# A new order within each slot for five instruction queues of a four-layer graph network kernel

## The chip, the cores and the metric

The kernel runs on one core of a Trainium2 chip. The metric is device time in microseconds of one execution; the kernel before was timed in three runs and profiled in one more. The engines are named as in the profile: PE is TensorE's matmul stream, DVE is VectorE, ACT is ScalarE, POOL is GpSimd, and SP is SyncE, whose queue issues all DMAs. Each engine runs its own list of instructions strictly in order, and waits on semaphores that other engines raise.

## What is computed

For 128 graphs of 128 nodes with 128 features (`x`, `adj`), four graph layers follow one another, each with a residual and a LayerNorm:

```python
x = layernorm(x + L0(x, adj))        # logmap0, adj @ x, expmap0, project: norms, artanh, tanh
x = layernorm(x + L1(x, adj))        # GRU, 5 layers, below
x = layernorm(x + L2(x, adj))        # degree-normalised adj @ (x W^T + b)
x = layernorm(x + L3(x, adj))        # layernorm, relu(adj @ h @ W_rel + b + h @ W_root), + x

A = (adj != 0)
for l in range(5):                   # L1
    m = h @ weight[l]
    agg = A^T m
    r = sigmoid(W_ir agg + W_hr h + b); z = sigmoid(W_iz agg + W_hz h + b)
    n = tanh(W_in agg + b_in + r * (W_hn h + b_hn))
    h = (1 - z) * n + z * h
```

The operands of the GRU matmuls are split into a high and a low f16 part, three matmuls for each product.

## The kernel before

The 128 graphs are taken in 8 batches of 16 (`BG`), each batch in 4 groups of 4 graphs (`G`, `C`), so that a group's features are a 128x512 tile. The GRU of one batch is 5 layers times 4 groups: 20 **slots** (`S`), numbered t = 0 to 19, and slot t does the gates of group t % 4 in layer t // 4. Every engine's program is `slot(b, t)`, called by `run` for batches -1 to 9: -1 to 1 unrolled, 2 to 5 as a hardware loop over whole batches, the rest unrolled. Batch -1 has no gates and only prepares batch 0; batches 8 and 9 only finish.

Into each slot the stages around the GRU are laid. What belongs before the GRU (constants `PRE_...`) is done for batch b + 1, and what belongs after it (`POST_...`) for batch b - 1. A constant gives the slot of group 0, and groups 1 to 3 follow in the next three slots (`due`); stages of all four groups at once are `due_batch`. **What order the pieces have inside a slot is the order of the `for` blocks in the code of each engine**, and there is no scheduler.

The gates of slot t go like this. PE: `p_r` (6 matmuls), the part of `p_n` that reads h (3), the aggregation `p_agg` of the next slot, then stages, then `p_z` (6) and the part of `p_n` that reads the aggregate (3). ACT: sigmoid into `r_s` (L560), `agg_hi` of the next slot (L564), stages, sigmoid on `p_z` (L601), `hs_st` = h in f16 (L606), tanh into `c_s` (L617). DVE: `p_n` = (`p_n` + bias) * `r_s` (L728), `p_z` * `d_s` (L733) and `h_st` (L737) of the slot before, `agg_lo` of the next (L751), then stages. POOL: `d_s` = h - `c_s` of the slot before (L449), stages, the low part of `hs_st` (L516). SP: a transposing DMA `hs_st` to `n_st` for the aggregation three slots on, and the loads, copies and stores. PE can do the second part of `p_n` only after L728 and can finish `p_r` of the next slot only after L751.

The stages that the prediction speaks of, with their slots: norm of x (`PRE_NORM` 2, POOL pow L455), artanh series (`PRE_ART_SERIES` 5, DVE), its logarithm (`PRE_ART_LN` 6, ACT L630) and end (`PRE_ART_END` 6, DVE L877 and L718), ball norm (`PRE_BALL_NORM` 9, POOL pow L496), ball end (`PRE_BALL_END` 12, DVE L773 and L777, after ACT's tanh L621), residual `v1` (`PRE_V` 12, DVE L810), LayerNorm 1 (`PRE_LN` 15 on DVE, `PRE_LN_POW` 16 on POOL, `PRE_X1` 16 on ACT), inverse root of the degree (`PRE_DINV` 13, POOL pow L507); LayerNorm 2 (`POST_V2_BN` 0 and `POST_LN2` 4 on DVE, L317 to L330, `POST_LN2_POW` 4 on POOL), LayerNorm 3 (`POST_LN3_POW` 12 on POOL, three small instructions), its application `POST_X3` 12 on ACT, the last convolution's relu (`POST_CONV` 15, ACT L609) and residual `v4` (`POST_V4` 15, DVE L819), LayerNorm 4's pow (`POST_LN4_POW` 25, that is slot 5 of the next batch, POOL L336) and the output's scaling (`POST_OUT` 25, DVE L868). `DINV_MOVE` 0 copies the degrees on (DVE L858, L863).

## Time and profile before

| | us |
|---|---|
| median of 3 runs | 1143.09 |
| lowest, highest | 1141.67, 1143.64 |
| the profiled execution, its own time | 1146.49 |
| its span in the profile | 1144.7 |
| mean granted clock of TensorE | 0.959 of full speed |

The span is 1.8 us shorter than the profiled execution's time, which is 3.4 us over the median. In the page's slices PE is at 8 to 9 tenths from the fourth slice to the third from last, DVE at 8 to 9, ACT at 7 to 9, POOL at 6 to 8. Gate slots run from 73.1 us to 1071 us of the span. Read by the starts of L728, one for each slot, a batch in the middle takes from 126.0 to 129.6 us for its 20 slots, batch 0 takes 117.1 us and the last takes 111 us for 19. A row of the timeline gives the start in us from the span's start, the duration in us, engine, line, operation, output<-inputs, shapes, and in brackets how long the engine had been idle before it and who ended that.

### The profile page before, as it was taken

Reading aid. Unit: us, or ns where it says so; the run is one execution under the profiler, and the core shown is the slowest. Engines: PE = TensorE matmul, PEld = TensorE weight load, DVE = VectorE, ACT = ScalarE, POOL = GpSimd, SP = SyncE. Lnnn points to the kernel's source line nnn. Section 1 sums busy time; section 2 is a strip of 40 time slices with the busy share of each in tenths; the row PEclk is TensorE's granted clock in tenths of the full one; section 3 lists DMA queues with packets and bytes.
Section 4 is the critical chain, followed back from the end, with each engine's and each line's share of the span. In section 5 each row is a group of like instructions: output and inputs, shape, how many; then the busy total and the mean of one; then the engine's idle time right before and its main releaser. Section 6 shows DMA issues by size and latency. Waiting matters only on the chain.

```text
span 1144.7 us, 21335 instructions
## 1 busy us (share of the span) xinstructions
PE 984.3 (86%) x6252; PEld 598.9 (52%) x6252; DVE 915.4 (80%) x2390; ACT 894.1 (78%) x2001; POOL 784.6 (69%) x875
## 2 busy tenths in 40 slices
PE   3378968998998899998998899998998899999554
PEld 2334524565655565465645565464655465556344
DVE  3637497869898898989898888989899889885644
ACT  4497848887989788887989789887988788777342
POOL 3386657867688777868678777968687766855251
PEclk9679999999999999999999999999999999999767
DMA  4033224322523333332423233332514231432011
GB/s 113 19 102 84 47 56 139 83 43 52 139 47 98 62 65 121 86 80 46 143 42 95 62 71 114 83 83 46 148 37 111 48 62 60 97 75 61 19 38 37
DMA packets 204340, 86.18 MB, mean 75 GB/s; under 512 B 140624, under 2 KB 191952, under 8 KB 204240
## 3 DMA queue, kind: packets, MB, share of 16 engines
q1 hardware_dynamic: 204240, 85.10, 30.7%
q8 instruction: 32, 0.52, 0.2%
q14 instruction: 68, 0.56, 0.2%
HBM read 17.90 MB, written 8.39 MB: 23 GB/s over the span
## 4 chain that ended last, share of the span: by engine, by line
PE 40%; DVE 22%; POOL 15%; ACT 12%; issue 10%; DMA 0%; SPq 0%; POOLq 0%; DVEq 0%; ACTq 0%
POOL d_s L449 4%; DVE v L810 3%; PE p_a L1022 3%; DVE p_z L733 3%; PE p_n L955 3%; PE p_b L1037 3%; PE p_b L1038 3%; PE p_r L959 2%; PE p_r L955 2%; PE p_r L956 2%; PE p_n L956 2%; PE p_n L959 2%; PE p_agg L976 2%; PE p_z L959 2%; PE p_z L956 2%
## 5 line engine op out<-in xcount | busy, mean ns | idle before, releaser
L516 POOL TENSOR_TENSOR hs_st<-h_st,hs_st 128x512 f16<-128x512 f32 x128 | 148.8, 1162 | 138.1 <-ACT hs_st L606 137.9
L449 POOL TENSOR_TENSOR d_s<-h_st,c_s 128x512 f32<-128x512 f32 x128 | 163.1, 1274 | 52.1 <-ACT c_s L617 52.1
L728 DVE SCALAR_TENSOR_TENSOR p_n<-p_n,bias_hn,r_s 128x512 f32<-128x512 f32 x160 | 120.6, 754 | 78.1 <-ACT r_s L560 70.9
L601 ACT ACTIVATE p_z<-p_z,bias_rz,down 128x512 f32<-128x512 f32 x160 | 119.5, 747 | 51.4 <-PE p_z L959 50.8
L560 ACT ACTIVATE r_s<-p_r,bias_rz,down 128x512 f32<-128x512 f32 x160 | 123.7, 773 | 10.0 <-issue 5.2
L606 ACT ACTIVATE hs_st<-h_st 128x512 f16<-128x512 f32 x128 | 80.0, 625 | 65.3 <-DVE h_st L737 65.0
L553 ACT ACTIVATE res<-res,ln 128x128 f32<-128x128 f32 x256 | 105.0, 487 | 24.6 <-POOL ln L480 14.9
L955 PE MATMUL p_n<-agg_hi,v_hi 128*128 128x512 f16 x160 | 61.9, 387 | 71.7 <-DVE p_n L728 71.7
L617 ACT ACTIVATE c_s<-p_n,bi,down 128x512 f32<-128x512 f32 x160 | 123.0, 769 | 0.0
L751 DVE TENSOR_TENSOR agg_lo<-p_agg,agg_hi 128x512 f16<-128x512 f32 x160 | 109.0, 681 | 8.6 <-ACT agg_hi L564 8.6
L737 DVE TENSOR_TENSOR h_st<-p_z,c_s 128x512 f32<-128x512 f32 x160 | 110.7, 692 | 5.5
L733 DVE TENSOR_TENSOR p_z<-p_z,d_s 128x512 f32<-128x512 f32 x160 | 110.4, 690 | 5.3 <-POOL d_s L449 5.3
L564 ACT ACTIVATE agg_hi<-p_agg 128x512 f16<-128x512 f32 x160 | 95.0, 594 | 13.6 <-PE p_agg L976 9.7
L336 POOL TENSOR_TENSOR ln<-ln,half 128x4 f32<-128x4 f32 x64 | 64.8, 1013 | 36.1 <-DVE ln L330 36.1
L976 PEld LDWEIGHTS p_agg<-linked,n_st 128*128 128x128 f16 x1024 | 67.9, 98 | 30.4 <-DMA n_st<-hs_st 0.3
L976 PE MATMUL p_agg<-linked,n_st 128*128 128x128 f16 x1024 | 78.1, 219 | 0.0
L819 DVE SCALAR_TENSOR_TENSOR v<-res,ln,p_b 128x128 f32<-128x128 f32 x128 | 35.9, 344 | 50.0 <-ACT p_b L609 50.0
L868 DVE TENSOR_SCALAR v<-v,ln 128x128 f32<-128x128 f32 x128 | 66.7, 581 | 9.9 <-POOL ln L338 9.5
L955 PEld LDWEIGHTS p_n<-agg_hi,v_hi 128*128 128x128 f16 x160 | 15.5, 97 | 112.7 <-DVE p_n L728 101.5
L553 ACT ACTIVATE x_pre<-v,ln 128x128 f32<-128x128 f32 x128 | 52.7, 483 | 22.6 <-POOL ln L338 22.6
L810 DVE SCALAR_TENSOR_TENSOR v<-v,ball,x_in 128x128 f32<-128x128 f32 x128 | 67.9, 591 | 0.3
L959 PE MATMUL p_r<-agg_lo,v_hi 128*128 128x512 f16 x160 | 61.9, 387 | 4.2 <-DVE agg_lo L751 3.0
...
## 6 DMA issues: line engine op xcount, KB each, us to landing
...
n_st<-hs_st SPq DMA_TRANSPOSE x128, 3.1
...
```

The lines of the kernel that those rows point to most:

```text
L449: pool.tensor_tensor(d_s[:, u % 2], h_old[:, u % G], c_s[:, u % 2], ALU.subtract).then_inc(d_ready, 1)
L516: pool.tensor_tensor(hs_st[:, u % G, 1], h_st[:, u % G], hs_st[:, u % G, 0], ALU.subtract)\
L553: last = act.activation(dst[:, g, c], src[:, g, c], ACT.Identity, bias=col(ln[:, shift], g, c), scale=col(ln[:, scale], g, c))
L560: act.activation(r_s[:, t % 2], p_r[:, :], ACT.Sigmoid, bias=bias_rz[:, 0:1], scale=down[:, 0:1])\
L601: act.activation(p_zg[t % 2][:, :], p_zg[t % 2][:, :], ACT.Sigmoid, bias=bias_rz[:, 1:2], scale=down[:, 1:2]).then_inc(z_ready, 1)
L617: act.activation(c_s[:, t % 2], p_n[t % 2][:, :], ACT.Tanh, bias=bi[:, 2:3], scale=down[:, 2:3])\
L728: dve.scalar_tensor_tensor(out=p_n[t % 2][:, :], in0=p_n[t % 2][:, :], scalar=bias_hn[:, 0:1], in1=r_s[:, t % 2], op0=ALU.add, op1=ALU.mul ...
L733: dve.tensor_tensor(p_zg[u % 2][:, :], p_zg[u % 2][:, :], d_s[:, u % 2], ALU.mult).then_inc(zd_done, 1)
L737: dve.tensor_tensor(h_st[:, u % G], p_zg[u % 2][:, :], c_s[:, u % 2], ALU.add).then_inc(h_done, 1)
L955: pe.matmul(bank[:, :], hi, xh, start=start, stop=False, skip_group_check=onto)
L959: return pe.matmul(bank[:, :], hi, xl, start=False, stop=stop, skip_group_check=onto)
L976: last = pe.matmul(p_agg[:, P * c:P * c + P], n_old[:, g, part, c], linked[:, g, P * c:P * c + P], start=(part == 0), stop=(part == 1))
```

## The change

All instructions stay; their order inside a slot changes on SP, POOL, ACT, DVE and PE, and two POOL stages come one slot earlier.

- Constants: `PRE_NORM` from 2 to 1, `PRE_DINV` from 13 to 12.
- SP: the transposing DMA goes behind the copies and loads of its slot; `adjT_post` goes ahead of the load of x.
- POOL: LayerNorm 1's pow goes ahead of `d_s`; LayerNorm 4's pow ahead of LayerNorm 2's; off-diagonal and degree stages and `x_tan` ahead of LayerNorm 3's pow.
- ACT: the eviction of `adjT_pre`, that of `v1`, and the logarithm go ahead of `POST_X2` and the squares; that of `rel` goes behind `PRE_X1`; the relu goes ahead of the z sigmoid; `POST_X3` and the ball's tanh go ahead of `c_s`.
- DVE: LayerNorm 2 goes behind L728; `linked` goes ahead of `p_z` * `d_s`; LayerNorm 3 ahead of LayerNorm 4; `DINV_MOVE` and the degree reduction ahead of `POST_V2_BN`; some stages that never share a slot change places.
- PE: the turn of adj (`PRE_IN`) goes ahead of the turns of x1 and h; `POST_Y` ahead of `POST_X3T` (these two never share a slot).

The diff, cut to its core:

```diff
-PRE_NORM = 2
+PRE_NORM = 1
...
-PRE_DINV = 13
+PRE_DINV = 12
...
             def slot(b, t):
+                for p, g in due(b, t, PRE_LN_POW, 1):
+                    ln_pool(pool, ln1, ln1_step, LN_STEPS, p, g, ln1_pow, ln1_ready)
                 for m, u in earlier(b, t, 1):
                     h_old = h_first if u < G else h_st
                     ge(pool, cand_ready, S * m + u + 1)
                     pool.tensor_tensor(d_s[:, u % 2], h_old[:, u % G], c_s[:, u % 2], ALU.subtract).then_inc(d_ready, 1)
-                for p, g in due(b, t, PRE_LN_POW, 1):
-                    ln_pool(pool, ln1, ln1_step, LN_STEPS, p, g, ln1_pow, ln1_ready)
...
-                for q, g in due(b, t, POST_LN3_POW, -1):
...
+                for q, g in due(b, t, POST_LN4_POW, -1):
+                    ln_pool(pool, ln4, ln4_step, LN_STEPS, q, g, ln4_pow, ln4_ready)
                 for q, g in due(b, t, POST_LN2_POW, -1):
...
@@ ACT
+                for p in due_batch(b, t, PRE_ART_LN, 1):
+                    ge(act, art_step, ART_STEPS * p + 7)
+                    act.activation(art[:, 11], art[:, 7], ACT.Ln).then_inc(art_ln_done, 1)
                 for q, g in due(b, t, POST_X2, -1):
                     ge(act, ln2_ready, G * q + g + 1)
...
+                for q, g in due(b, t, POST_CONV, -1):
+                    ge(act, conv_ps, G * q + g + 1)
+                    act.activation(p_b[:, :], p_b[:, :], ACT.Relu).then_inc(relu_ready, 1)
                 if live(b):
                     ge(act, gates_ps, 4 * (S * b + t) + 3)
...
+                for q, g in due(b, t, POST_X3, -1):
+                    ge(act, ln3_ready, G * q + g + 1)
+                    apply(res, res, ln3, g, x3_ready)
+                for p in due_batch(b, t, PRE_BALL, 1):
+                    ge(act, ball_norm, G * (p + 1))
+                    act.activation(ball[:, 2], ball[:, 1], ACT.Tanh).then_inc(ball_tanh, 1)
                 if live(b):
                     ge(act, gates_ps, 4 * (S * b + t) + 4)
...
@@ DVE
-                for q in due_batch(b, t, POST_LN2, -1):
-                    ln_dve(dve, st2, ln2, ln2_step, LN_STEPS, q, st2_done, x2_ready)
                 if live(b):
                     ge(dve, gates_ps, 4 * n + 2)
...
+                for q in due_batch(b, t, POST_LN2, -1):
+                    ln_dve(dve, st2, ln2, ln2_step, LN_STEPS, q, st2_done, x2_ready)
+                if t >= S - G and live(b + 1):
+
+                    g = t - (S - G)
+                    ge(dve, agg_ps, S * b + t + 1)
...
```

How that moves instructions is seen at three places; all are of batch 1, and the full batches 2 to 6 repeat it.

DVE at the end of slot 3 and in slot 4. Before (L705 takes the statistics of group 3 for LayerNorm 2, L317 to L330 are LayerNorm 2's pass, L728 opens slot 4):

```order
L705 BN_STATS st<-res 128x6 x4
L850 TENSOR_REDUCE deg_pre<-adj_off 128x4
L317 TENSOR_TENSOR ln<-st 128x16
L318 TENSOR_TENSOR ln<-st 128x16
L319 TENSOR_TENSOR ln<-st 128x16
L321 TENSOR_TENSOR ln<-ln 128x16
L323 TENSOR_SCALAR ln<-ln 128x16
L325 SCALAR_TENSOR_TENSOR ln<-ln 128x16
L330 TENSOR_SCALAR ln<-ln 128x16
L728 SCALAR_TENSOR_TENSOR p_n<-p_n,bias_hn,r_s 128x512
L733 TENSOR_TENSOR p_z<-p_z,d_s 128x512
```

The same place on DVE after the change, where L726 is the line that was L728 and L740 the one that was L733:

```order
L867 TENSOR_REDUCE deg_pre<-adj_off 128x4
L705 BN_STATS st<-res 128x6 x4
L726 SCALAR_TENSOR_TENSOR p_n<-p_n,bias_hn,r_s 128x512
L317 TENSOR_TENSOR ln<-st 128x16
L318 TENSOR_TENSOR ln<-st 128x16
L319 TENSOR_TENSOR ln<-st 128x16
L321 TENSOR_TENSOR ln<-ln 128x16
L323 TENSOR_SCALAR ln<-ln 128x16
L325 SCALAR_TENSOR_TENSOR ln<-ln 128x16
L330 TENSOR_SCALAR ln<-ln 128x16
L740 TENSOR_TENSOR p_z<-p_z,d_s 128x512
```

The slot's first gate operation now stands ahead of the seven small ones, and the product with `d_s` behind them.

ACT from the slot's `agg_hi` on, slot 6 into slot 7, before (L553 applies LayerNorm 2, L594 evicts `zT`, L630 is the logarithm):

```order
L564 ACTIVATE agg_hi<-p_agg 128x512
L553 ACTIVATE res<-res,ln 128x128 x4
L594 ACTIVATE zT<-p_b 128x512
L601 ACTIVATE p_z<-p_z,bias_rz,down 128x512
L606 ACTIVATE hs_st<-h_st 128x512
L617 ACTIVATE c_s<-p_n,bi,down 128x512
L630 ACT_TABLE_LOAD
L630 ACTIVATE art<-art 128x16
L560 ACT_TABLE_LOAD
L560 ACTIVATE r_s<-p_r,bias_rz,down 128x512
```

The same stretch of ACT after the change (L584 is the logarithm, L601 evicts `zT`, L607 is the z sigmoid, L612 `hs_st`, L626 `c_s`):

```order
L564 ACTIVATE agg_hi<-p_agg 128x512
L584 ACT_TABLE_LOAD
L584 ACTIVATE art<-art 128x16
L553 ACTIVATE res<-res,ln 128x128 x4
L601 ACTIVATE zT<-p_b 128x512
L607 ACT_TABLE_LOAD
L607 ACTIVATE p_z<-p_z,bias_rz,down 128x512
L612 ACTIVATE hs_st<-h_st 128x512
L626 ACTIVATE c_s<-p_n,bi,down 128x512
L560 ACTIVATE r_s<-p_r,bias_rz,down 128x512
```

The two table loads stood between `c_s` and the next `r_s`, and now stand ahead of the z sigmoid.

POOL in slot 12, before (L459, L462 and L464 are LayerNorm 3's pow, product and pow, L496 the ball norm of group 3):

```order
L449 TENSOR_TENSOR d_s<-h_st,c_s 128x512
L459 TENSOR_TENSOR ln<-ln,half 128x4
L462 TENSOR_TENSOR ln<-ln 128x4
L464 TENSOR_TENSOR ln<-ln,half 128x4
L496 TENSOR_TENSOR ball<-ball,half 128x4
```

POOL in slot 12 after the change (L483 is the degree's pow, L507 the ball norm):

```order
L451 TENSOR_TENSOR d_s<-h_st,c_s 128x512
L483 TENSOR_TENSOR deg_pre<-deg_pre,half 128x4
L493 TENSOR_TENSOR ln<-ln,half 128x4
L496 TENSOR_TENSOR ln<-ln 128x4
L498 TENSOR_TENSOR ln<-ln,half 128x4
L507 TENSOR_TENSOR ball<-ball,half 128x4
```

The pow of the degree is one more instruction ahead of the ball norm in this slot.

## Rows read from the trace of the kernel before

**Rows 1.** Page, part 1: engine, busy us, share of the span, instructions

```profile
PE 984.3 (86%) x6252; PEld 598.9 (52%) x6252; DVE 915.4 (80%) x2390; ACT 894.1 (78%) x2001; POOL 784.6 (69%) x875
```

**Rows 2.** Timeline of batch 4, PE: start, us, what, [idle before, releaser]

```profile
576.80 0.39 PE L955 MATMUL p_n<-agg_hi,v_hi 128*128 128x512 f16 x1 [1.23 <-DVE p_n L728]
...
582.76 0.39 PE L955 MATMUL p_n<-agg_hi,v_hi 128*128 128x512 f16 x1 [0.38 <-DVE p_n L728]
...
598.88 0.39 PE L955 MATMUL p_n<-agg_hi,v_hi 128*128 128x512 f16 x1 [0.87 <-DVE p_n L728]
...
610.97 0.39 PE L955 MATMUL p_n<-agg_hi,v_hi 128*128 128x512 f16 x1 [1.67 <-DVE p_n L728]
...
618.12 0.39 PE L955 MATMUL p_n<-agg_hi,v_hi 128*128 128x512 f16 x1 [1.50 <-DVE p_n L728]
...
656.86 0.39 PE L955 MATMUL p_n<-agg_hi,v_hi 128*128 128x512 f16 x1 [2.56 <-DVE p_n L728]
```

**Rows 3.** Timeline around slot 4 of batch 4: ACT, POOL and DVE

```profile
595.40 0.78 ACT L560 ACTIVATE r_s<-p_r,bias_rz,down 128x512 f32<-128x512 f32 x1
...
596.03 1.27 POOL L449 TENSOR_TENSOR d_s<-h_first,c_s 128x512 f32<-128x512 f32 x1
597.26 1.05 POOL L455 TENSOR_TENSOR art<-art,half 128x4 f32<-128x4 f32 x1
...
596.08 1.26 DVE L317 TENSOR_TENSOR ln<-st 128x16 f32<-128x16 f32 x1
597.26 0.18 DVE L318 TENSOR_TENSOR ln<-st 128x16 f32<-128x16 f32 x1
...
598.06 0.76 DVE L728 SCALAR_TENSOR_TENSOR p_n<-p_n,bias_hn,r_s 128x512 f32<-128x512 f32 x1
...
600.06 0.68 DVE L751 TENSOR_TENSOR agg_lo<-p_agg,agg_hi 128x512 f16<-128x512 f32 x1
```

**Rows 4.** Timeline of slots 6 and 7 of batch 4: ACT, POOL and DVE

```profile
613.59 1.28 ACT L630 ACT_TABLE_LOAD   x1
...
615.12 1.28 ACT L560 ACT_TABLE_LOAD   x1
616.41 0.78 ACT L560 ACTIVATE r_s<-p_r,bias_rz,down 128x512 f32<-128x512 f32 x1
...
612.98 1.16 POOL L516 TENSOR_TENSOR hs_st<-h_st,hs_st 128x512 f16<-128x512 f32 x1 [0.29 <-ACT hs_st L606]
614.10 1.27 POOL L449 TENSOR_TENSOR d_s<-h_st,c_s 128x512 f32<-128x512 f32 x1
...
612.75 2.95 DVE L868 TENSOR_SCALAR v<-v,ln 128x128 f32<-128x128 f32 x4
...
617.30 0.76 DVE L728 SCALAR_TENSOR_TENSOR p_n<-p_n,bias_hn,r_s 128x512 f32<-128x512 f32 x1 [0.65 <-ACT r_s L560]
```

**Rows 5.** Timeline of slots 12 and 13 of batch 4: POOL and DVE

```profile
650.95 1.01 POOL L496 TENSOR_TENSOR ball<-ball,half 128x4 f32<-128x4 f32 x1
...
656.52 1.01 POOL L507 TENSOR_TENSOR deg_pre<-deg_pre,half 128x4 f32<-128x4 f32 x1
...
651.99 0.25 DVE L773 RECIPROCAL ball<-ball 128x16 f32<-128x16 f32 x1 [0.53 <-POOL ball L496]
...
656.06 0.74 DVE L728 SCALAR_TENSOR_TENSOR p_n<-p_n,bias_hn,r_s 128x512 f32<-128x512 f32 x1
```

**Rows 6.** Windows: stretch, its us, engines' busy us, then TensorE's clock, DMA share, GB/s

```profile
657.00:661.00 4.00, 4.00 (x14) 1.88 (x13) 3.96 (x6) 2.84 (x7) 2.66 (x3) 0.59 0.00 0
```

**Rows 7.** Timeline, slot 0 of batch 4: DVE

```profile
580.46 1.18 DVE L858 COPY deg_post<-deg_mid 128x32 f32<-128x32 f32 x1
```

**Rows 8.** Timeline, slot 18 of batch 4: DVE

```profile
694.81 1.12 DVE L819 SCALAR_TENSOR_TENSOR v<-res,ln,p_b 128x128 f32<-128x128 f32 x4 [1.20 <-ACT p_b L609]
```

**Rows 9.** Timeline, slot 7 of batch 0: DVE

```profile
111.20 0.76 DVE L728 SCALAR_TENSOR_TENSOR p_n<-p_n,bias_hn,r_s 128x512 f32<-128x512 f32 x1 [1.28 <-ACT r_s L560]
```

**Rows 10.** Timeline, after the last gate slot: POOL

```profile
1086.97 1.01 POOL L336 TENSOR_TENSOR ln<-ln,half 128x4 f32<-128x4 f32 x1
```

More of the change, by code:

```diff
@@ L426, in slot @@
                         sp.dma_start(x1_post[:, g], x1_pre[:, g]).then_inc(x1_post_in[g], 16)
+                for m, u in earlier(b, t, 1):
+                    if u < SN:
+                        split, = counts(SN * m + u + 1)
+                        ge(sp, s_set_act, SET_MASK)
+                        ge(sp, hl_ready, split)
+                        sp.dma_start_transpose(n_st[:, u % G].rearrange("p s c d -> p (s c) d"),
+                                               hs_st[:, u % G].rearrange("p s w -> p (s w)")).then_inc(n_turned[u % G], 16)
+                for q, g in due(b, t, POST_OUT + 1, -1):
+                    at, rows = counts(q * BG + C * g, G * q + g + 1)
+                    ge(sp, out_ready, rows)
+                    dst = out[bass.ds(at, C), :, :].rearrange("c n d -> n c d")
+                    sp.dma_start(dst, v4[:, g]).then_inc(out_stored[g], 16)
             run(sp, slot)
@@ L564, in slot @@
                     act.activation(agg_hi[:, u % 2], p_agg[:, :], ACT.Copy).then_inc(agg_hi_ready, 1)
-                for q, g in due(b, t, POST_REL, -1):
-                    ge(act, rel_ps, G * q + g + 1)
-                    ge(act, conv_ps, G * q + g - 1)
-                    act.activation(rel[:, g % 2].rearrange("p c o -> p (c o)"), p_a[:, :], ACT.Copy).then_inc(rel_ready, 1)
                 for p, g in due(b, t, PRE_X1T, 1):
@@ L618, in slot @@
                         .then_inc(cand_ready, 1)
-                for p in due_batch(b, t, PRE_BALL, 1):
-                    ge(act, ball_norm, G * (p + 1))
-                    act.activation(ball[:, 2], ball[:, 1], ACT.Tanh).then_inc(ball_tanh, 1)
                 for p, g in due(b, t, PRE_X1_HI, 1):
@@ L1007, in slot @@
                     read_by(b, "a", sup_ready, off_of(PRE_MM, g, 1), g)
+                for p, g in due(b, t, PRE_IN, 1):
+                    ge(pe, adj_loaded[g], 16 * (p + 1))
+                    claim(b, "a")
+                    turn(p_a, lambda c: adj_in[:, g, c], C).then_inc(adjT_ps, 1)
+                    read_by(b, "a", adjT_ready, off_of(PRE_IN, g, 1), g)
                 for p, g in due(b, t, PRE_X1T, 1):
@@ L1068, in slot @@
                     read_by(b, "a", v3_done, off_of(POST_Y, g, -1), g)
+                for q, g in due(b, t, POST_X3T, -1):
+                    ge(pe, x3_ready, G * q + g + 1)
+                    claim(b, "a")
+                    turn(p_a, lambda c: res[:, g, c], C).then_inc(x3T_ps, 1)
+                    read_by(b, "a", x3T_ready, off_of(POST_X3T, g, -1), g)
                 if t == S - 1:
```

241 lines of the change are left out of this document (105 added, 136 removed).

## The prediction

> **What bounds the kernel now.** Read the page's first part first: PE is busy for 984.3 us of 1144.7, and no other engine for more than 915.4 [rows 1]. So PE is near its bound, and nothing can be gained except where PE stands still. The matmul records of one full batch show where that is. From 575.98 to 704.59 us (batch 4) the waits of more than 0.3 us that DVE's L728 ends are these: 1.23 us in slot 0, 0.38 in slot 1, 0.87 in slot 4, 1.67 in slot 6, 1.50 in slot 7, a small one in slot 12, and 2.56 in slot 13 [rows 2]. The five other full batches show the same slots within a few tenths, but for slot 0, where the loop's edge adds some. Between these places PE's matmuls follow one another without a gap: an engine that becomes faster there moves nothing, and one that becomes slower costs nothing until its slack is gone. Each edit is therefore priced at the next of those waits. All of them mean the same: DVE came late with L728, so the question is what stood ahead of it on DVE.
>
> One behaviour is needed for the prices. DVE's small operation L317 took 1.26 us at 596.08, and L318, the same shape, 0.18. The first began just after POOL's `d_s` (596.03, 1.27 us) and ended 0.04 us after it [rows 3]. In slot 6 four scalings of the output took 2.95 us while two 128x512 operations of POOL ran [rows 4]. So a DVE operation on SBUF alone, started while a 128x512 operation of POOL runs, ends with that operation. While POOL's pow on 128x4 ran (597.26, 1.05 us), L318 still took 0.18 [rows 3]: small POOL work doesn't hold DVE.
>
> **Slot 4, LayerNorm 2 behind L728.** Sigmoid `r_s` of slot 4 ends at 595.40 + 0.78 = 596.18, so L728 could start at about 596.3 and starts at 598.06, since the seven operations stand ahead of it [rows 3]. Now it goes first, ends near 597.0, and L317 waits for the end of `d_s` at 597.30 as before. The six others still end at about 598.05. `p_z` and `h_st` follow, and `agg_lo` comes 0.68 us before its 600.06, because L728 has moved into time in which DVE was held anyway. PE then loses its 0.87 us, and waits for `agg_lo` some 0.5 instead of 0.2. Net gain 0.66 us.
>
> **Slots 5 and 6.** In slot 5 the artanh series and the first scaling fill DVE. POOL loses a pow of 1 us there, and reaches its `hs_st` and `d_s` earlier, inside the series and no longer inside the scaling. Two DVE operations are held either way. I take 0.42 of the 0.66 us as still there at the L728 of slot 6, because a held operation ends with POOL's and not before. In slot 6 ACT's two table loads (1.28 us each) stood between `c_s` and `r_s`, and L728 of slot 7 waited 0.65 us for that `r_s` [rows 4]. Now they run in time in which ACT waited for `h_st`. The z sigmoid ends at about 612.8 some 2 us later than before, the high part of `hs_st` begins 0.5 us later, and `r_s` begins near 614.0 instead of 616.41 [rows 4]. The scaling of group 1 starts near 612.4. POOL's `hs_st` starts near 613.4 instead of 612.98, so it no longer holds the scaling but the four operations that end the artanh: they end near 616.4. L728 of slot 7 starts at about 616.45 instead of 617.30 [rows 4]. So slots 4 to 7 together give 0.85 us, of which PE has 1.50 us of waiting to give [rows 2].
>
> **Slots 18 to 1.** In slot 18 DVE waits 1.20 us for the relu [rows 8]. The relu now precedes the z sigmoid, so `v4` comes earlier by about 1 us, but L728 of slot 19 is then bound by its `r_s`: 0.3 us arrives at slot 0, where PE has 1.23 [rows 2]. In slots 15 to 17 the same edit gives nothing, since PE doesn't wait there. In slot 0 the copy of the degrees took 1.18 us, held by POOL's off-diagonal product [rows 7]. Ahead of `POST_V2_BN` it meets the tail of a `d_s` and takes about 0.75: 0.45 us, at slot 1's wait [rows 2].
>
> **Slot 12, the degree's pow and LayerNorm 3 first.** Here the change costs. DVE waits 0.53 us for the ball norm of group 3, which ran at 650.95 [rows 5]. A pow of 1.01 us [rows 5] is put ahead of it, and POOL had no idle time there. ACT applies LayerNorm 3 before the ball's tanh, but that is done by the time the norm comes. So ball end, `v1` of group 0 and L728 of slot 13 (656.06) [rows 5] come 0.95 us later, and PE's gap of 2.56 us [rows 2] becomes 3.5. In slot 13 `v1` now meets one POOL operation fewer, which wins back some 0.15. Cost 0.8 us. After the gap PE ran from 657 to 661 us at 0.59 of its clock [rows 6], that is mostly at 1.2 GHz instead of 2.4. Of the six full batches three (those of 528, 658 and 914 us) show this in slot 13, one (272 us) in slot 12 and 13, and two don't show it.
>
> **Moves with no price.** SP's transposing DMA waits for POOL's `hs_st` and is needed three slots on, about 13 us after it lands. The copies now ahead of it have been released by then. The eviction of `rel` behind `PRE_X1` in slot 16 leaves PE's turn of x3 with 0 to 0.2 us of waiting; I take 0. In slot 8 the eviction of `v1` goes ahead of LayerNorm 2, which delays `r_s` by 0.5 us, with about 1 us to spare. `linked` ahead of `p_z` leaves `agg_lo` where it was. LayerNorm 1's pow ahead of `d_s` delays `d_s` of slot 15 by over 1 us, and it ends as `linked` does.
>
> **The sum.** A full batch: -0.3 - 0.45 - 0.85 + 0.8 = -0.8 us, six times: -4.8. Batch 0 has no LayerNorm 2 and no scaling, and its L728 of slot 7 waited 1.28 us for `r_s` [rows 9]; with the loads moved it gains 1.5, and loses 0.6 in slots 16 and 17, where the pow ahead of `d_s` isn't covered by PE: -0.9. The last batch has slots 0 and 4 but no ball and no artanh: -1.2. After the gates LayerNorm 4's pow now stands ahead of LayerNorm 2's, and each is 1.01 us [rows 10] and a small product, 1.2 in all; the chain there is one of waits, and I take +0.9 us. Together -6.0 us against the profiled span. The profiled execution lies 3.4 us above the median; the gain is taken off the median: 1143.09 - 6.0 = **1137.1 us**, 0.5% faster. The parts of a gain I trust to half its size either way: -3 to -9 us, 1134 to 1140.
>
> **Rival 1: the scalings run free.** If the held operations on DVE in slots 5 and 6 become one fewer in each, 1.1 us apiece come off. PE can give 1.67 + 1.50 us there [rows 2], so up to 1.6 us a batch more than above, in six batches -9: 1128. For it: four scalings took 2.95 us with two POOL operations beside them [rows 4]. Against it: the two operations of POOL still fall into DVE's series of small ones.
>
> **Rival 2: no difference.** The extra wait in slot 12 eats the rest, or slot 4's `agg_lo` doesn't come earlier because POOL's next operation holds LayerNorm 2. Without slot 4's gain (-0.66) the batch gives 0.15 us: about -1 us in all, 1142. That includes a rule of a page, weighed next.
>
> Small POOL work was seen not to hold DVE [rows 3]. The Trainium skill (SBUF — State Buffer, section "SBUF: two separate sides") says otherwise: the port pair shared by VectorE and GpSimd is a lock held for the whole instruction, whoever starts first. By that rule the pow of the norm, queued right behind `d_s`, would hold LayerNorm 2 in slot 4.
>
> By the rows, a mechanism of this kernel in which the pow (1.05 us [rows 3]) holds one of the seven: slot 4 costs 0.35 instead of gaining 0.66, the batch comes to +0.2 us, and with the ends 1144. Since L318 passed the same pow in 0.18 us, I give it 4%.
>
> **Rival 3, slower: slot 12.** The gap of 3.5 us brings the slow clock into every full batch, for longer than now. From 657 to 661 us PE did at 0.59 what takes 2.4 us at full clock [rows 6], so 1.6 us are lost each time, and three batches more make 4.8 us. With the 0.95 us paid in full in six batches and slots 4 to 7 giving half of the 0.85, a batch is at +0.6: +3.6, with the ends -1.2, so +7 us: 1150. It decides if PE's wait before slot 13 is above 3.2 us and the clock falls in five batches or six. For it: the clock fell at 2.56 us already. Against it: where it didn't fall, PE waited 0.6 us in slot 14 for L728, so a part of the 1.6 is covered.
>
> **How the numbers follow.** Forecast 0.50, rival 1 0.12, rival 2 0.16 and the page's rule 0.04, rival 3 0.18. About 0.2% (2.3 us) is what a measurement of this kernel can tell from no change. Faster by more: 0.50 + 0.12 less a little for a forecast that falls short, 0.60. Within: 0.20. Slower: 0.20. The range goes from rival 1's 1128 to 1148, short of the end of rival 3, with about 0.2 outside.
>
> **What would show it.** In a full batch of the changed kernel: PE's wait in slot 4 under 0.3 us; in slot 7 under 1; table loads ahead of the z sigmoid, and `r_s` of slot 7 not the releaser of L728; the copy of the degrees near 0.75 us; PE's wait in slot 13 near 3.5 us; a full batch of the loop about 0.8 us shorter. Wrong would be a wait of PE in a slot that had none, 16 above all, or `c_s` as the releaser of `d_s` with more idle time in slots 12 to 15, where LayerNorm 3's application now precedes `c_s`.

## The result, and the profile after

| | before | after |
|---|---|---|
| median, us | 1143.37 (1141.67 to 1143.76, 4 runs) | 1131.52 (1131.11 to 1132.32, 4 runs) |
| ratio, 95% interval | | 0.989 (0.9878 to 0.9903) |
| profiled execution, its own time | 1146.49 | 1131.11 |
| its span | 1144.7 | 1129.3 |
| mean granted clock of TensorE | 0.959 | 0.952 |

The change makes the kernel 11.9 us faster. The forecast was 6.0 us: the direction was right and the size half of what came. The 1131.5 us lie outside the forecast's own 1134 to 1140, and inside the full range of 1128 to 1148. The two profiled spans differ by 15.4 us, more than the medians do, because the one of before lay 3.4 us above its median, as the prediction noted. The engine line of the page after, which answers to [rows 1]:

```profile
PE 984.9 (87%) x6252; PEld 603.3 (53%) x6252; DVE 893.9 (79%) x2390; ACT 895.6 (79%) x2001; POOL 782.8 (69%) x875
```

PE does the same work in a shorter span. DVE is busy 21.5 us less (915.4 to 893.9) with the same 2390 instructions. Both kernels have the same instructions, and a DVE operation that POOL holds counts as busy while it is held; so DVE is held for less time in all. That is the first hint of where the forecast fell short.

PE's timeline in batch 4 of the kernel after (L726 is the line that was L728), to be read beside [rows 2]:

```profile
563.90 0.39 PE L955 MATMUL p_n<-agg_hi,v_hi 128*128 128x512 f16 x1 [0.79 <-DVE p_n L726]
...
586.74 0.39 PE L959 MATMUL p_r<-agg_lo,v_hi 128*128 128x512 f16 x1 [0.34 <-DVE agg_lo L751]
...
597.09 0.39 PE L955 MATMUL p_n<-agg_hi,v_hi 128*128 128x512 f16 x1 [1.85 <-DVE p_n L726]
...
603.28 0.39 PE L955 MATMUL p_n<-agg_hi,v_hi 128*128 128x512 f16 x1 [0.55 <-DVE p_n L726]
...
642.81 0.61 PE L955 MATMUL p_n<-agg_hi,v_hi 128*128 128x512 f16 x1 [3.36 <-DVE p_n L726]
```

Slot 0 waits 0.79 us instead of 1.23. Slot 4's wait for L728 is gone, and 0.34 us for `agg_lo` is left. Slot 6 waits 0.18 longer, slot 7 one microsecond less (0.55 after 1.50), and slot 13 0.8 longer (3.36 after 2.56).

Slots 6 and 7 of the same batch, ACT, POOL and DVE, to be read beside [rows 4] (L584 is the logarithm, L607 the z sigmoid, L860 the output's scaling):

```profile
593.88 1.28 ACT L584 ACT_TABLE_LOAD   x1
...
597.43 1.28 ACT L607 ACT_TABLE_LOAD   x1
...
599.40 0.62 ACT L612 ACTIVATE hs_st<-h_st 128x512 f16<-128x512 f32 x1
...
600.10 1.20 POOL L516 TENSOR_TENSOR hs_st<-h_st,hs_st 128x512 f16<-128x512 f32 x1 [2.30 <-ACT hs_st L612]
601.25 1.26 POOL L451 TENSOR_TENSOR d_s<-h_st,c_s 128x512 f32<-128x512 f32 x1
...
598.87 1.10 DVE L860 TENSOR_SCALAR v<-v,ln 128x128 f32<-128x128 f32 x4
...
600.09 1.24 DVE L718 TENSOR_TENSOR art<-art 128x16 f32<-128x16 f32 x2
601.36 1.19 DVE L718 TENSOR_TENSOR tan_scale<-art 128x16 f32<-128x16 f32 x1
602.48 0.74 DVE L726 SCALAR_TENSOR_TENSOR p_n<-p_n,bias_hn,r_s 128x512 f32<-128x512 f32 x1
```

The second table load makes `hs_st` late on ACT, so POOL stands idle for 2.30 us. In that time DVE's four scalings run in 1.10 us, where they had taken 2.95. POOL's two large operations now hold small ones: `tan_scale` takes 1.19 us and ends with POOL's `d_s` at 602.5. L726 follows at once and waits for no `r_s`.

Slot 12 of batch 4, POOL, ACT and DVE, beside [rows 5] (L483 degree's pow, L507 ball norm, L553 here `POST_X3`, L622 the ball's tanh, L799 and L803 the ball's end):

```profile
633.71 1.01 POOL L483 TENSOR_TENSOR deg_pre<-deg_pre,half 128x4 f32<-128x4 f32 x1
...
636.90 1.01 POOL L507 TENSOR_TENSOR ball<-ball,half 128x4 f32<-128x4 f32 x1
...
636.51 1.63 ACT L553 ACTIVATE res<-res,ln 128x128 f32<-128x128 f32 x4
638.05 0.20 ACT L622 ACTIVATE ball<-ball 128x16 f32<-128x16 f32 x1
...
637.94 0.25 DVE L799 RECIPROCAL ball<-ball 128x16 f32<-128x16 f32 x1 [1.33 <-POOL ball L507]
638.38 0.68 DVE L803 SCALAR_TENSOR_TENSOR ball<-ball 128x16 f32<-128x16 f32 x1 [0.18 <-ACT ball L622]
```

DVE's wait for the ball norm went from 0.53 to 1.33 us, and a second, small one for the tanh stands behind it.

The starts of L728 (after: L726) divide a batch into its slots. For batch 4, the us from one start to the next, of both kernels and of three experiments below:

| slot | before | logarithm alone | LayerNorm 2 alone | both | after |
|---|---|---|---|---|---|
| 3 | 6.00 | 6.04 | 4.22 | 4.22 | 4.20 |
| 4 | 4.19 | 4.18 | 5.27 | 5.26 | 5.26 |
| 5 | 7.92 | 7.90 | 7.91 | 7.89 | 8.09 |
| 6 | 7.13 | 6.35 | 7.14 | 5.38 | 6.20 |
| 7 | 6.55 | 6.93 | 6.55 | 7.95 | 6.92 |
| 8 and 9 | 12.51 | 12.11 | 12.50 | 12.05 | 12.11 |
| 3 to 9 | 44.30 | 43.51 | 43.59 | 42.75 | 42.78 |

### The profile page after: what moved, and what is told of

It reads as the page before. It is cut to its first block, busy times and chain, and to the rows that moved or that the text cites. A ratio compares the mean times of both kernels' runs of the same rounds, so it can differ in the third digit from the quotient of the medians.

```text
span 1129.3 us, 21335 instructions
## 1 busy us (share of the span) xinstructions
PE 984.9 (87%) x6252; PEld 603.3 (53%) x6252; DVE 893.9 (79%) x2390; ACT 895.6 (79%) x2001; POOL 782.8 (69%) x875
## 4 chain that ended last, share of the span: by engine, by line
PE 44%; DVE 19%; POOL 13%; ACT 12%; issue 10%; SPq 1%; DMA 0%; DVEq 0%; POOLq 0%; ACTq 0%
POOL d_s L451 3%; PE p_n L955 3%; PE p_r L959 3%; PE p_agg L976 3%; PE p_n L956 3%; PE p_r L955 3%; PE p_n L959 3%; PE p_r L956 3%; PE p_a L1027 3%; DVE p_z L740 2%; PE p_b L1037 2%; PE p_z L959 2%; PE p_z L956 2%; PE p_z L955 2%; PE p_b L1038 2%
## 5 line engine op out<-in xcount | busy, mean ns | idle before, releaser
L726 DVE SCALAR_TENSOR_TENSOR p_n<-p_n,bias_hn,r_s 128x512 f32<-128x512 f32 x160 | 120.6, 753 | 104.5 <-ACT r_s L560 99.5
L607 ACT ACTIVATE p_z<-p_z,bias_rz,down 128x512 f32<-128x512 f32 x160 | 119.7, 748 | 43.1 <-PE p_z L959 42.7
L553 ACT ACTIVATE res<-res,ln 128x128 f32<-128x128 f32 x256 | 104.8, 484 | 26.8 <-POOL ln L472 16.6
L626 ACT ACTIVATE c_s<-p_n,bi,down 128x512 f32<-128x512 f32 x160 | 122.9, 768 | 0.0
L740 DVE TENSOR_TENSOR p_z<-p_z,d_s 128x512 f32<-128x512 f32 x160 | 110.4, 690 | 13.3 <-POOL d_s L451 13.3
L612 ACT ACTIVATE hs_st<-h_st 128x512 f16<-128x512 f32 x128 | 80.1, 626 | 48.1 <-DVE h_st L744 47.2
L553 ACT ACTIVATE x_pre<-v,ln 128x128 f32<-128x128 f32 x128 | 52.7, 493 | 17.0 <-POOL ln L338 16.8
L507 POOL TENSOR_TENSOR ball<-ball,half 128x4 f32<-128x4 f32 x32 | 32.2, 1007 | 44.7 <-DVE ball L748 44.7
L959 PE MATMUL p_n<-agg_lo,v_hi 128*128 128x512 f16 x160 | 61.8, 386 | 0.0
L956 PE MATMUL p_n<-agg_hi,v_lo 128*128 128x512 f16 x160 | 61.7, 385 | 0.0
```

Source lines behind the costliest of these rows:

```text
L553: last = act.activation(dst[:, g, c], src[:, g, c], ACT.Identity, bias=col(ln[:, shift], g, c), scale=col(ln[:, scale], g, c))
L607: act.activation(p_zg[t % 2][:, :], p_zg[t % 2][:, :], ACT.Sigmoid, bias=bias_rz[:, 1:2], scale=down[:, 1:2]).then_inc(z_ready, 1)
L626: act.activation(c_s[:, t % 2], p_n[t % 2][:, :], ACT.Tanh, bias=bi[:, 2:3], scale=down[:, 2:3])\
L726: dve.scalar_tensor_tensor(out=p_n[t % 2][:, :], in0=p_n[t % 2][:, :], scalar=bias_hn[:, 0:1], in1=r_s[:, t % 2], op0=ALU.add, op1=ALU.mul ...
L740: dve.tensor_tensor(p_zg[u % 2][:, :], p_zg[u % 2][:, :], d_s[:, u % 2], ALU.mult).then_inc(zd_done, 1)
L956: pe.matmul(bank[:, :], lo, xh, start=False, stop=False, skip_group_check=onto)
```

## The experiments

The ratios are to the kernel before, timed beside each; in brackets the 95% interval. The times are medians.

**1. The logarithm alone.** The kernel before, with:

```diff
@@ ACT
+                for p in due_batch(b, t, PRE_ART_LN, 1):
+                    ge(act, art_step, ART_STEPS * p + 7)
+                    act.activation(art[:, 11], art[:, 7], ACT.Ln).then_inc(art_ln_done, 1)
                 for q, g in due(b, t, POST_X2, -1):
...
-                for p in due_batch(b, t, PRE_ART_LN, 1):
```

> The kernel before with one edit: ACT's logarithm (and so its two table loads) goes ahead of POST_X2, as in the changed kernel. Theory A, the forecast's sizes: the scaling of slot 6 stays held by POOL's two 128x512 operations (near 2.9 us), L728 of slot 7 comes only as early as DVE's tan_scale lets it, 0.6 us; PE's wait in slot 7 falls from 1.50 to about 0.9 us; six batches 3.6 us, batch 0 another 1.5: 1138 us, ratio 0.9955. Theory B, from the changed kernel's trace: the second load delays hs_st on ACT, so POOL's hs_st starts after the scaling has ended; the scaling takes 1.1 us, PE's wait in slot 7 falls to 0.5 to 0.6 us, batch 0 gains 2 or more: 1135 us, ratio 0.993. Theory C: the gain comes back as a longer wait in slot 8 or 9, time as before.

Measured: 1135.40 us, 0.9932 (0.9918 to 0.9946). Batch 4, DVE and POOL, at the end of slot 6 (L868 is the scaling):

```profile
603.54 1.11 DVE L868 TENSOR_SCALAR v<-v,ln 128x128 f32<-128x128 f32 x4
...
606.19 1.19 DVE L718 TENSOR_TENSOR tan_scale<-art 128x16 f32<-128x16 f32 x1
607.30 0.74 DVE L728 SCALAR_TENSOR_TENSOR p_n<-p_n,bias_hn,r_s 128x512 f32<-128x512 f32 x1
...
604.97 1.16 POOL L516 TENSOR_TENSOR hs_st<-h_st,hs_st 128x512 f16<-128x512 f32 x1 [1.50 <-ACT hs_st L609]
```

Theory B: the scaling ends at 604.65, before POOL's `hs_st` starts, and takes 1.11 us. Slots 3 to 9 are 0.79 us shorter, and in batch 0, which has no scaling, L728 of slot 7 comes 1.97 us earlier (7.14 to 5.17). Six times 0.79 and 1.97 make 6.7 us of the 7.8 measured; the rest lies in the interval.

**2. LayerNorm 2 alone.** The kernel before, with:

```diff
@@ DVE
-                for q in due_batch(b, t, POST_LN2, -1):
-                    ln_dve(dve, st2, ln2, ln2_step, LN_STEPS, q, st2_done, x2_ready)
...
                                              in1=r_s[:, t % 2], op0=ALU.add, op1=ALU.mult).then_inc(t_done, 1)
+                for q in due_batch(b, t, POST_LN2, -1):
+                    ln_dve(dve, st2, ln2, ln2_step, LN_STEPS, q, st2_done, x2_ready)
```

> The kernel before with one edit: DVE's pass of LayerNorm 2 goes behind L728 of slot 4. Theory A, the forecast's sizes: PE's wait in slot 4 falls from 0.87 to 0.2 to 0.4 us and 0.42 us of that is left at slot 6, so six batches and the last give 3 us: 1140 us, ratio 0.9975. Theory B: DVE's scaling in slot 5 ends with POOL's d_s, which is not earlier, so PE's wait in slot 6 grows by as much as the one in slot 4 falls; only the last batch, with no artanh, keeps 0.6: within 0.1% of before.

Measured: 1137.39 us, 0.9951 (0.9933 to 0.9969). More than either theory. The table shows why: slots 3 and 4 together are 0.70 us shorter, and slots 5 and 6 are what they were (7.91 and 7.14), though the scaling of slot 6 is as held as before:

```profile
605.72 2.95 DVE L868 TENSOR_SCALAR v<-v,ln 128x128 f32<-128x128 f32 x4
...
605.24 0.63 ACT L606 ACTIVATE hs_st<-h_st 128x512 f16<-128x512 f32 x1 [1.69 <-DVE h_st L737]
...
605.94 1.16 POOL L516 TENSOR_TENSOR hs_st<-h_st,hs_st 128x512 f16<-128x512 f32 x1 [0.29 <-ACT hs_st L606]
607.06 1.27 POOL L449 TENSOR_TENSOR d_s<-h_st,c_s 128x512 f32<-128x512 f32 x1
```

What holds DVE there are POOL's `hs_st` and, right behind it, `d_s`. POOL's `hs_st` waits for ACT's half of it, and that half for DVE's own `h_st`, which comes earlier with the gates. The hold moves with the chain and takes nothing back. The last batch is 0.5 us shorter. Six times 0.7 and 0.5 are 4.7 us, within the interval of 3.5 to 7.7.

**3. Both.** The two diffs together.

> Both single edits together, nothing else. If they are independent, the gain is the sum of the two alone. Theory A: a full batch 0.85 us shorter, batch 0 1.5, the last 0.6: 1136 us. Theory B: a full batch 1.2 to 1.5 us shorter, PE's waits near 0.35 in slot 4, 1.9 in slot 6, 0.55 in slot 7: 1133 us, ratio 0.991. If more than 1 us of the changed kernel's gain in slots 4 to 7 comes from POOL's new order or the earlier PRE_NORM, this kernel's slot 6 waits well over 2 us.

Measured: 1130.24 us, 0.9886 (0.9868 to 0.9904). Batch 4 is shorter by 1.55 us in slots 3 to 9, the sum of the two single edits (0.79 and 0.71). The six full batches are shorter there by 1.39 to 1.59 us, 9.1 in all. These two edits alone give as much as the whole change (0.989): all others together net nothing that can be told apart. Slots 6 and 7 of batch 4 take 5.38 and 7.95 us, those of batches 2 and 3 of the same kernel 6.35 and 6.93, with the same sum within 0.05. In batch 4 the last small operation of the artanh starts during POOL's `hs_st` and ends with it, ahead of `d_s`; in batch 3 it starts 0.1 us after `d_s` and ends with that. Slot 7 makes it even.

**4. The degree's pow back in slot 13.** The changed kernel, with:

```diff
-PRE_DINV = 12
+PRE_DINV = 13
```

> The changed kernel with PRE_DINV back at 13, all else as changed. Theory A, the forecast's price of slot 12: the pow of the degree stood ahead of the ball norm for 0.95 us; with it gone PE's wait before slot 13 goes from 3.36 to about 2.5 us and each of six batches is 0.8 us shorter: 4.8 us off the changed kernel's 1131.5, 1126.7 us, ratio to before 0.9855. Theory B: about half, since slots 12 to 14 together lost only 0.5 us a batch by the two profiles: 1128.5 us, ratio 0.987. Theory C: the wait in slot 13 is set by LayerNorm 3's application, now ahead of the ball's tanh on ACT, and doesn't move: 1131.5.

Measured: 1127.35 us, 0.9851 (0.9836 to 0.9866), 4.5 us better than the changed kernel by the ratios, with about 2 of uncertainty. Batch 4, DVE in slot 12 and PE behind it:

```profile
637.77 0.25 DVE L799 RECIPROCAL ball<-ball 128x16 f32<-128x16 f32 x1 [0.53 <-POOL ball L507]
639.01 0.18 DVE L803 SCALAR_TENSOR_TENSOR ball<-ball 128x16 f32<-128x16 f32 x1 [0.99 <-ACT ball L622]
...
642.99 0.61 PE L955 MATMUL p_n<-agg_hi,v_hi 128*128 128x512 f16 x1 [2.92 <-DVE p_n L726]
```

The wait for the norm is 0.53 us again as in [rows 5], but now the tanh is waited for 0.99 us, since `POST_X3` (1.6 us) stands ahead of it on ACT. PE's wait falls only to 2.92. So the 0.8 us of slot 12 had two causes: 0.45 the pow, and 0.35 the place of `POST_X3` (experiment 7), which the pow had hidden. Slot 12 of the six full batches is 2.8 us shorter in all with the pow back; the 4.5 us of the ratios are more, but not beyond their uncertainty.

**5. The relu and the copies.** The kernel before, with:

```diff
@@ ACT
+                for q, g in due(b, t, POST_CONV, -1):
+                    ge(act, conv_ps, G * q + g + 1)
+                    act.activation(p_b[:, :], p_b[:, :], ACT.Relu).then_inc(relu_ready, 1)
                 if live(b):
                     ge(act, gates_ps, 4 * (S * b + t) + 3)
...
-                for q, g in due(b, t, POST_CONV, -1):
...
@@ DVE
+                if t == DINV_MOVE:
...
+                for p, g in due(b, t, PRE_DEG, 1):
...
                 for q, g in due(b, t, POST_V2_BN, -1):
```

> The kernel before with the two edits of slots 18 to 1: the relu ahead of the z sigmoid on ACT, and DINV_MOVE and the degree reduction ahead of POST_V2_BN on DVE. Theory A, the forecast's prices: 0.3 and 0.45 us for each of six batches, 0.3 and 0.2 in the last: 5 us off, 1138.5 us, ratio 0.9957; the copy of the degrees takes 0.75 instead of 1.18 us. Theory B: the two single edits of slots 4 to 7 together already reached the changed kernel's time, so all the rest nets nothing and these two must pay for what slot 12 and the end lose: the changed kernel lost 4.2 us in slot 12 (by the kernel with PRE_DINV at 13) and about 3 at the end, so this kernel gains 6 or more: 1137 us. Theory C: they gain nothing and the losses were not there either: 1143.

Measured: 1142.59 us, 0.9992 (0.9981 to 1.0003). Nothing that can be measured. Batch 2, DVE's copies of the degrees and POOL beside them:

```profile
318.52 0.73 DVE L829 COPY deg_post<-deg_mid 128x32 f32<-128x32 f32 x1
319.36 1.13 DVE L834 COPY deg_mid<-deg_pre 128x32 f32<-128x32 f32 x1
...
319.18 1.27 POOL L501 TENSOR_TENSOR adj_off<-adj_in,offdiag 128x512 f32<-128x512 f32 x1
```

The first copy takes 0.73 us as forecast. But now the second, of which the forecast had said nothing, runs into POOL's off-diagonal product and takes 1.13. So it is in batches 1, 2 and 6; in 3 to 5 the copies take 0.17 and 1.10.

**6. The end put back.** The changed kernel, with:

```diff
@@ POOL
-                for q, g in due(b, t, POST_LN4_POW, -1):
-                    ln_pool(pool, ln4, ln4_step, LN_STEPS, q, g, ln4_pow, ln4_ready)
                 for q, g in due(b, t, POST_LN2_POW, -1):
...
+                for q, g in due(b, t, POST_LN4_POW, -1):
+                    ln_pool(pool, ln4, ln4_step, LN_STEPS, q, g, ln4_pow, ln4_ready)
```

> The changed kernel with one edit: POOL's LayerNorm 4 pow stands behind LayerNorm 2's again. Theory A, the forecast's price: 0.9 us at the end of the program and nothing in the loop: 1130.6 us. Theory B, from the changed kernel's trace: at the end the wait is 1.4 us longer to LayerNorm 3's pow, and where PE then waits longer its clock is lower in the two convolutions behind it (0.52 and 0.88 of full speed instead of 0.57 and 1.00), which took 2.8 us more; this kernel gets back 3 to 4 us: 1128 us. Theory C: the order also makes the scaling of slot 6 start earlier, so the loop loses 0.3 us a batch without it and the time stays at 1131.

Measured: 1130.94 us, 0.9877 (0.9862 to 0.9891), against 0.989 (0.9878 to 0.9903) of the changed kernel: 1.5 us, less than the two intervals. Windows behind the gates (columns as in [rows 6]), first the kernel before, then after, from LayerNorm 3's pow to the first `v4`, and from there to the last:

```profile
1105.90:1120.50 14.60, 9.11 (x44) 7.81 (x44) 0.02 (x2) 7.72 (x18) 8.57 (x12) 0.57 0.00 0
1120.50:1132.70 12.20, 8.35 (x68) 7.76 (x68) 6.00 (x25) 5.32 (x11) 0.00 (x0) 1.00 0.01 1
```

```profile
1087.70:1103.40 15.70, 10.30 (x44) 8.99 (x44) 0.04 (x1) 7.70 (x18) 8.56 (x12) 0.52 0.00 1
1103.40:1117.30 13.90, 9.98 (x68) 9.29 (x68) 6.02 (x25) 5.38 (x11) 0.00 (x0) 0.88 0.00 0
```

With the same instructions the two stretches are 1.1 and 1.7 us longer, at a lower granted clock. Theory B took that for a result of the order; it isn't steady. From the last L728 to the end of the span the three profiles with LayerNorm 4 first (this kernel's parent, and experiments 4 and 9) have 79.9, 77.0 and 76.5 us, and the ten with LayerNorm 2 first 75.5 to 77.4, mean 76.2. The last two of the three lie inside the range of the ten and 0.6 us above its mean, so what the order costs there can't be told from nothing. The 79.9 of the kernel after stand alone, and its lower clock goes with them; whether its other executions had it too, no profile shows. In the last batch the new order gives back 0.75 us (108.95 instead of 109.7).

**7. Slot 12 and the end put back.** The changed kernel with the diffs of experiments 4 and 6, and:

```diff
@@ ACT
-                for q, g in due(b, t, POST_X3, -1):
...
-                for p in due_batch(b, t, PRE_BALL, 1):
...
                 if live(b):
                     ge(act, gates_ps, 4 * (S * b + t) + 4)
...
+                for p in due_batch(b, t, PRE_BALL, 1):
...
+                for q, g in due(b, t, POST_X3, -1):
```

> The changed kernel with slot 12 and the end put back: PRE_DINV 13, the ball's tanh and POST_X3 behind c_s on ACT, LayerNorm 4's pow behind LayerNorm 2's on POOL. With PRE_DINV at 13 alone PE still waited 2.92 us before slot 13, and DVE's L803 waited 0.99 us for the tanh behind POST_X3. Theory A: the tanh's place is worth the other 0.35 us a batch: PE's wait is 2.56 us again, DVE's wait for the tanh is gone, and with the end this comes to 4.2 + 2 + 1 to 3 us off 1131.5: 1123 to 1124 us, ratio 0.983. Theory B: with c_s earlier POOL's d_s comes earlier and holds one of LayerNorm's or the ball's operations on DVE instead: PE's wait stays at 2.9 and the time at 1126.

Measured: 1123.67 us, 0.9827 (0.9814 to 0.984). Theory A. L726 to L726 in slot 12 of batch 4 is 7.36 us (8.15 in the changed kernel, 7.70 with the pow back, 7.35 before), and PE's wait behind it 2.57.

**8. The four edits priced as gains.** The kernel before with the diffs of experiments 1, 2 and 5.

> The kernel before with the four edits that the forecast priced as gains, and none of those priced as losses or at nothing: LayerNorm 2 behind L728, the logarithm ahead of POST_X2, the relu ahead of the z sigmoid, DINV_MOVE and the degree reduction ahead of POST_V2_BN. If the four are independent: 13.4 (measured for the first two) + 5 (forecast for the others) = 18 us off, 1125 us, ratio 0.984. If slots 18 to 1 give nothing: 1130 us. If this is slower than the kernel with slot 12 and the end put back, then some move priced at nothing is a gain.

Measured: 1128.84 us, 0.9859 (0.9845 to 0.9873). Slower than experiment 7 by 3.7 us by the ratios, and the two intervals don't meet, so a move priced at nothing is a gain. The slots show it: from L726 to L726 slot 0 of batches 1, 2 and 6 takes 7.16, 7.23 and 7.16 us here and 6.22, 6.31 and 6.22 in experiment 7. There a pow of 128x4 (`PRE_NORM`, now in slot 1) stands between POOL's `d_s` and the off-diagonal product. Three batches with 0.93 us each are 2.8 of the 3.7.

**9. `PRE_NORM` back at 2.** The changed kernel, with:

```diff
-PRE_NORM = 1
+PRE_NORM = 2
```

> The changed kernel with PRE_NORM back at 2. Theory A, the forecast's: it matters only in slot 5, where POOL has a pow of 1 us more, and that is within 0.1 us a batch: 1131.5 us, ratio 0.989. Theory B, from the slots of the last runs: in slot 1 this pow of 128x4 stands on POOL just behind d_s, at the time when DVE's second copy of the degrees runs; without it POOL's 128x512 off-diagonal product takes its place and holds the copy for 1.1 us instead of 0.18. PE's wait for L728 of slot 1 grows from 0.2 to about 1.1 us in the batches with no wait at slot 0, 0.3 to 0.9 us a batch: 1135 us, ratio 0.992.

Measured: 1132.78 us, 0.9897 (0.9881 to 0.9914). The time agrees with theory A, and the interval ends just short of B's 0.992. The slots agree with B in three batches of six: slot 0 takes 7.17, 7.24 and 7.18 us in batches 1, 2 and 6, but 5.73 to 6.63 in the others, where PE waits at the loop's edge anyhow. So the mechanism of B is in the trace, and its price isn't in the time. In this profile the clock falls in slot 13 of two batches, in that of the kernel after in four, and slots 12 to 14 of the six batches are 3.8 us shorter; that hides it in the spans, and the medians don't settle it.

**10. Experiment 5 with `PRE_NORM` at 1.**

```diff
-PRE_NORM = 2
+PRE_NORM = 1
```

> The kernel before with relu ahead of the z sigmoid, DINV_MOVE and the degree reduction ahead of POST_V2_BN, and PRE_NORM 1: the kernel that gave nothing (ratio 0.9992) and one constant more. Theory A: still nothing, 1142.5. Theory B: the copies together then take 0.74 + 0.18 us instead of 0.73 + 1.13, PE's wait in slot 1 falls by 0.9 us where it had 1.1, so 3 to 5 us off: 1139 us, ratio 0.996.

Measured: 1141.36 us, 0.9968 (0.9955 to 0.998). This one constant takes the pair from no gain that can be told to 3.7 us, which is 2.7 more by the ratios; slot 0 of batches 1, 2 and 6 is shorter by 0.95, 0.92 and 0.95, 2.8 in all. Batch 2, the same place as in experiment 5:

```profile
318.46 0.74 DVE L829 COPY deg_post<-deg_mid 128x32 f32<-128x32 f32 x1
319.30 0.18 DVE L834 COPY deg_mid<-deg_pre 128x32 f32<-128x32 f32 x1
...
319.12 1.00 POOL L455 TENSOR_TENSOR art<-art,half 128x4 f32<-128x4 f32 x1
320.09 1.26 POOL L501 TENSOR_TENSOR adj_off<-adj_in,offdiag 128x512 f32<-128x512 f32 x1
```

One copy, one start time, two neighbours: 1.13 us beside POOL's 128x512 product, 0.18 beside its 128x4 pow. PE's wait in slot 1 goes from 1.11 to 0.20.

**11. The ball's chain first.** Experiment 7's kernel, with the three steps of the ball moved forward inside their slots:

```diff
@@ POOL
+                for p, g in due(b, t, PRE_BALL_NORM, 1):
...
                 for q, g in due(b, t, POST_LN3_POW, -1):
...
@@ ACT
+                for p in due_batch(b, t, PRE_BALL, 1):
...
                 if live(b):
                     ge(act, gates_ps, 4 * (S * b + t) + 4)
...
@@ DVE
+                for p, g in due(b, t, PRE_BALL_MAX, 1):
...
                 for m, u in earlier(b, t, 1):
                     ge(dve, z_ready, S * m + u + 1)
```

> The kernel with slot 12 and the end put back (ratio 0.9827), and the ball's chain moved forward in its slot: DVE's maximum for the ball ahead of the product with d_s, POOL's ball norm ahead of LayerNorm 3's pow, ACT's ball tanh ahead of c_s. Theory A: DVE's v1 then starts near 3 us after L728 instead of 4.4, before POOL's hs_st, and isn't held by it (1.1 us instead of 2.1); the statistics end near 5 us and L728 of slot 13 waits for r_s instead, near 5.9 us after the last instead of 7.36. PE's wait before slot 13 falls from 2.56 to about 1.1 us, and with it the fall of TensorE's clock there, which costs about 1 us each time and was there in four batches of six: 9 to 13 us off 1123.7, 1112 us, ratio 0.972. Theory B: LayerNorm 3's pows, now later by 1 us, push POOL's hs_st and d_s into v1, which is held for 2 us as before, and only 0.5 us a batch are won: 1120 us. Theory C: POST_X3 comes late by them and PE's turn of x3 in slot 13 waits: no gain.

Measured: 1112.99 us, 0.9719 (0.9705 to 0.9734). Theory A's 1112, within the interval. Batch 4, slot 12: DVE, POOL, and PE behind them:

```profile
628.61 0.24 DVE L799 RECIPROCAL ball<-ball 128x16 f32<-128x16 f32 x1
629.00 0.18 DVE L803 SCALAR_TENSOR_TENSOR ball<-ball 128x16 f32<-128x16 f32 x1
629.21 1.14 DVE L808 SCALAR_TENSOR_TENSOR v<-v,ball,x_in 128x128 f32<-128x128 f32 x4
...
631.83 0.76 DVE L726 SCALAR_TENSOR_TENSOR p_n<-p_n,bias_hn,r_s 128x512 f32<-128x512 f32 x1 [0.58 <-ACT r_s L560]
...
626.85 1.01 POOL L493 TENSOR_TENSOR ball<-ball,half 128x4 f32<-128x4 f32 x1 [1.45 <-DVE ball L740]
...
630.04 1.32 POOL L516 TENSOR_TENSOR hs_st<-h_st,hs_st 128x512 f16<-128x512 f32 x1
...
632.65 0.39 PE L955 MATMUL p_n<-agg_hi,v_hi 128*128 128x512 f16 x1 [1.12 <-DVE p_n L726]
```

The ball's end waits for nobody, `v1` runs in 1.14 us instead of 2.09, PE's wait is 1.12 us, and L726 is now released by `r_s`. In none of the six full batches does the clock fall in slot 13. Slots 12 to 14 of the six full batches are 10.1 us shorter than in experiment 7's profile, 8.8 of them in slot 12. This kernel beats both: 2.8% faster than before, 1.7% faster than the change. The three moves weren't tried one by one.

## Why the prediction was half right

**What held.** PE is the bound, its waits for L728 are the only place where time is won, and the order of what stands ahead of L728 on DVE decides. Of what the prediction said would show it: PE's wait in slot 7 is under 1 us (0.55), the table loads stand where they should and `r_s` no longer releases the L726 of slot 7, PE's wait in slot 13 is 3.36 us (forecast 3.5), and no slot got a new wait that repeats from batch to batch. PE's wait in slot 4 is 0.34 us where under 0.3 was said. The copy is 0.74 us in batches 1, 2 and 6, and 0.83 to 1.25 in 3 to 5. A batch of the loop was to be 0.8 us shorter: the four of them together went from 513.2 to 507.2 us, 1.5 each.

**The step that failed: slots 4 to 7.** The forecast had 0.85 us a batch; experiment 3 shows 1.55 in the very slots. Two sizes in it were wrong.

- "I take 0.42 of the 0.66 us as still there at the L728 of slot 6, because a held operation ends with POOL's and not before." All of it is still there (0.71, experiment 2). The sentence took the end of POOL's operation as fixed. It isn't: that operation stands in a chain that starts from DVE's `h_st`, and comes earlier with everything else.
- The logarithm's own share was then 0.43 us, and is 0.79 (experiment 1). The forecast saw that POOL's `hs_st` would no longer hold the scaling, but put part of the artanh's end behind the hold, at 616.4. In the trace the last of the small operations is the one that is held; it ends with `d_s` and nothing comes after it.

In six batches that is 0.7 each: -5.1 becomes -9.3. Batch 0 gave 2.0 us by the logarithm where 1.5 were taken. Together these are 4.7 of the 5.9 us that were missing.

**A second step that failed: slots 15 to 18 of batch 0.** The prediction took a loss of 0.6 us in slots 16 and 17, from LayerNorm 1's pow ahead of `d_s`. The profile has a gain of 0.86 in slots 15 to 18. Slot 15 of batch 0, first before, then after:

```profile
161.78 3.07 DVE L810 SCALAR_TENSOR_TENSOR v<-v,ball,x_in 128x128 f32<-128x128 f32 x4
...
163.13 1.32 POOL L449 TENSOR_TENSOR d_s<-h_st,c_s 128x512 f32<-128x512 f32 x1
```

```profile
157.87 2.05 DVE L808 SCALAR_TENSOR_TENSOR v<-v,ball,x_in 128x128 f32<-128x128 f32 x4
...
163.12 1.26 POOL L451 TENSOR_TENSOR d_s<-h_st,c_s 128x512 f32<-128x512 f32 x1
```

With the pow ahead of it, `d_s` comes too late to hold `v1`, and the slot takes 6.44 us instead of 7.45. The six profiles with this order on POOL have slots 15 to 18 shorter by 0.86 to 0.89, the six others of the experiments by at most 0.03. No run moves the pow alone, so the reading rests on these rows. In the full batches these slots show no such gain (26.7 us at best after the change, 26.8 before). Between the loss that was taken and the gain are 1.5 us more; with the 4.7 they cover the 5.9, and the other terms, wrong as some are, must nearly cancel.

**Terms that were wrong and cancelled.** Slots 18 to 1 were to give 0.75 us a batch, 4.5 in all. The two edits named for it give nothing (0.9981 to 1.0003): what the first copy saves, the second loses. The gain that is there, 3.7 us, needs `PRE_NORM` at 1 on top of the two edits, and the prediction counted that constant only in slot 5. The relu's 0.3 us was not measured by itself.

Slot 12 was priced at 0.8 us net, and L726 of slot 13 is 0.80 us later. The cause given was half of it. The prediction said of `POST_X3` ahead of the tanh that it "is done by the time the norm comes". That is so only while the pow makes the norm late; take the pow away, and it costs 0.35 (experiments 4 and 7). At the end 0.9 us were taken; the profiles can't tell them from nothing, and the last batch gives 0.75 back.

**The sum of the parts.** By the ratios: 13.0 us by experiment 3, 3.7 by experiment 10, minus 4.5 for the pow, minus some 2 for `POST_X3`, and about 0 to 1 for the end. That makes 9 to 10 of the 12 measured; with the 2.8 us that slot 12's lengths give for the pow it is 11 to 12. Each of these numbers is uncertain by 1.5 to 2.5 us, so the sum is no proof that nothing is missing. Of the moves priced at nothing only `PRE_NORM` was tried by itself; SP's, PE's and the rest of POOL's, ACT's and DVE's were not.

**The rivals.** Rival 1 (the scalings run free) came true in its mechanism: they take 1.1 us in slots 5 and 6 of the kernel after. Its price didn't: other operations on DVE are held in their place. In slot 5 that are four steps of the artanh series, 2.81 us instead of 0.81, and slot 5 is even 0.17 longer. Rival 2 and the time by the page's rule (1144) fall with the result. The rule of the Trainium skill ("SBUF: two separate sides" of SBUF — State Buffer), a lock for the whole instruction whoever starts first, agrees with these traces for POOL's 128x512 operations (the copy of 1.13 us in experiment 5). Of POOL's 128x4 pow they show the contrary: the copy beside it takes 0.18 (experiment 10). Rival 3 (slot 12) had the right place and the right waiting time. Its 1150 was added up wrongly: the +0.6 of a batch holds the clock's 4.8 us already (without them it is -0.2), so its own terms give +2.4, about 1145.5. Its second half, the slow clock in every batch, didn't come: of the six full batches four show it in slot 13 after the change, as four did before.
